# Filling the table of sums during the preparation, from ScalarE's queue

## The chip, the cores and the metric

The kernel runs on one core of a Trainium2 chip. The metric is device time in microseconds (us) of one execution, lower is better; a time is given as the median of several executions. The engines named below are PE (TensorE, matmuls; PEld is its weight load), DVE (VectorE), ACT (ScalarE), POOL (GpSimd) and SP (SyncE). SP, ACT and POOL can issue transfers, which 16 DMA engines carry out.

## What is computed

The kernel computes one block of a graph network over 6250 nodes of 512 features and 100,000 edges sorted by destination. Only the first of its three parts, graph attention, is touched here.

```
def _L0_gnn_ref(feat, src, dst, W_src, b_src, W_dst, b_dst, W_val, b_val, attn_l, attn_r):
    feat_src = (feat @ W_src + b_src).reshape(N, HEADS, OUT_FEATS)
    feat_dst = (feat @ W_dst + b_dst).reshape(N, HEADS, OUT_FEATS)
    feat_v = (feat @ W_val + b_val).reshape(N, HEADS, OUT_FEATS)
    el = jnp.einsum('nhf,hf->nh', feat_src, attn_l)
    er = jnp.einsum('nhf,hf->nh', feat_dst, attn_r)
    e = el[src] + er[dst]
    e = jnp.where(e >= 0, e, NEG_SLOPE * e)
    e_max = jax.ops.segment_max(e, dst, num_segments=N)
    ...
    exp_e = jnp.exp(e - e_max[dst])
    denom = jax.ops.segment_sum(exp_e, dst, num_segments=N)
    a = exp_e / jnp.maximum(denom[dst], 1e-16)
    msg = feat_v[src] * a[:, :, None]
    rst = jax.ops.segment_sum(msg, dst, num_segments=N)
    ...
xn = _layernorm(x, axis=-1)
x = x + _L0_gnn_ref(xn, src, dst, ...) + _L0_mix_ref(xn[None], ...)[0]
x = x + _L0_ffn_ref(_layernorm(x, axis=-1)[None], ...)[0]
```

## The kernel before

`build` runs stages one after another: `prep_weights`, `prep_edges`, `project_nodes`, `edge_attention`, two merges, then linear attention and a mixture of experts. Each stage is a `Stage` scope: it allocates its tiles and semaphores, holds one block of code for each engine, and ends when every engine has come to the end of its part; then POOL clears the stage's semaphores and all engines meet at a barrier (lines 101 to 103). In a block each engine runs its instructions in the order written; semaphores order the engines among each other. An instruction that issues a transfer is done when the transfer is issued, and the transfer raises a semaphore by 16 when it has landed.

`prep_weights` loads the weights on SP's queue. The first six loads (`W_src`, `W_dst`, the two attention vectors and two biases) raise `loaded`; DVE waits for all six (line 186) and folds the attention vectors into the weights, ten pairs of multiply and reduce (lines 188 to 204). The value weights follow on the same queue. ACT has no work in this stage. `prep_edges` loads the destinations (line 526), turns them into numbers, ranks and penalties on DVE and PE, fills the table `er_edge` with zeros (line 529) and stores two tables (lines 532 and 534). ACT has none there either.

`project_nodes` goes over the 49 tiles of 128 nodes in seven macros of seven tiles (`over_macros`: macros 0 and 1, a loop over 2 to 5, and macro 6). For a tile, DVE normalizes x, PE transposes it, ACT copies the transposed tile from PSUM (`pn_xT`, line 342), PE multiplies it by the value weights (line 491), DVE adds the bias (lines 450 and 451), and SP stores `xnT`, `vtab` and `ertab` (lines 272 to 276). Beside that, each macro prepares the next one: SP loads its x (line 261), DVE searches for the group of edges in which each node begins, POOL gathers those groups' destinations (`pn_row`, line 296, with indices `pn_gi`), and ACT counts in them by `Sign` with an accumulator (`count_edges`, line 328), between its copies. POOL scatters the finished `er` values (line 307).

The table of sums is `acc` in HBM: one row of AW = 528 floats for each of the 6272 padded nodes, 128 rows of padding and 200 rows for the edges' groups. `edge_attention` later adds into it, so it must be filled before: 520 zeros and 8 times -1e30 in every row. In this kernel DVE writes such a row into the tile `pn_blank` at the start of `project_nodes` (lines 360 and 361); SP issues three transfers for the last 328 rows after the loads of macro 0 (lines 280 to 282), and one transfer for the 896 rows of each macro, behind the loads of the next macro and ahead of the stores of its own (line 267). At the end SP waits for all ten (line 284).

Of the kernel before, what the change touches and what calls it, by code (L numbers as in the profile page):

```python
# [32 lines left out]
P = 128  # L33
KC = D // P
TM = 7
# [71 lines left out]
def bc(ap, shape):  # L107
    return ap.to_broadcast(list(shape))
# [24 lines left out]
def prep_weights(nc, C, dram):  # L133

    with Stage(nc) as ctx:
# [20 lines left out]
        def _(pool):  # L156
# [20 lines left out]
            pool.wait_ge(const, 5)  # L177

        @block.vector
        def _(dve):  # L180

            nc.vector.memset(C["pair"][:, :], 0.0).then_inc(paired, 1)
            dve.wait_ge(paired, 1)
# [25 lines left out]
def project_nodes(nc, C, dram):  # L209
# [4 lines left out]
    with Stage(nc) as ctx:  # L214
# [17 lines left out]
        at = fixed(ctx, nc, "pn_at", [P, 2, TM], I32)  # L232
        blank = fixed(ctx, nc, "pn_blank", [P, AW])
        pT = [psum(ctx, nc, f"pn_pT{i}") for i in range(2)]
# [6 lines left out]

        (blanks, blanked, numbered, searched, measured, v, rooted, counted, normed, turned, kept, projected, biased, passed, passed_p,
         passed_v, edged) = sems(ctx, nc, "pn", "blanks blanked numbered searched measured v rooted counted normed turned kept projected biased "
                                         "passed passedp passedv edged")
# [10 lines left out]
        def _(sp):  # L255
# [7 lines left out]
            def macro(m, q, u, more=True):  # L263
                if more:
                    load(*next_of(m, q, u))

                sp.dma_start(acc_macros[m], bc(blank[:, :].unsqueeze(1), [P, TM, AW])).then_inc(blanked, 16)
                for j in range(TM):
                    n = m * TM + j
                    sp.wait_ge(kept, n + 1 + 2)  # L270
                    hold(sp, passed)
                    sp.dma_start(dram["xnT"][m, :, :, j * P:(j + 1) * P], xT[:, j, :, :]).then_inc(t_stored[j], 16)
                    sp.wait_ge(biased, n + 1 + 2)
                    hold(sp, passed)
                    sp.dma_start(v_rows[n], vr[:, j, :, :].rearrange("p a w -> p (a w)")[:, 0:VW]).then_inc(v_stored[j], 16)
                    sp.dma_start(er_rows[n], vr[:, j, 1, VH - H:VH]).then_inc(v_stored[j], 16)
            acc_macros = dram["acc"][0:NP, :].rearrange("(m j p) w -> m p j w", j=TM, p=P)
            load(0, 0, 0)
            sp.wait_ge(blanks, 2)
            sp.dma_start(dram["acc"][NP:NP + P, :], blank[:, :]).then_inc(blanked, 16)  # L280
            sp.dma_start(dram["acc"][NP + P:NP + P + GH, :], blank[0:GH, :]).then_inc(blanked, 16)
            sp.dma_start(dram["acc"][NP + P + GH:NP + P + NG, :], blank[0:GH, :]).then_inc(blanked, 16)
            over_macros(sp, macro, more=False)
            sp.wait_ge(blanked, 16 * (NM + 3))
            for j in range(TM):
# [73 lines left out]
        def _(dve):  # L359
            nc.vector.memset(blank[:, 0:D + H], 0.0).then_inc(blanks, 1)  # L360
            nc.vector.memset(blank[:, D + H:AW], LOW).then_inc(blanks, 1)
            dve.sem_inc(biased, 2)
# [1768 lines left out]
def build(nc, dram):  # L2131
    with ExitStack() as ctx:
# [10 lines left out]
        with ExitStack() as edges:  # L2143
# [5 lines left out]
            C["general"] = fixed(edges, nc, "c_general", [1, 1], I32)  # L2149
            with ExitStack() as nodes:  # L2150
                C["wval"] = fixed(nodes, nc, "c_wval", [P, KC, D + 2 * H])
                C["vbias"] = fixed(nodes, nc, "c_vbias", [P, D + 2 * H])
                C["begin"] = fixed(nodes, nc, "c_begin", [P, NG])
                prep_weights(nc, C, dram)
                prep_edges(nc, C, dram)
                project_nodes(nc, C, dram)
# [59 lines left out]
```

## Time and profile before

| | us |
|---|---|
| three runs | 3169.17, 3172.02, 3177.62 |
| median | 3172.02 |
| the profiled execution | 3175.47 |
| its span, first to last instruction | 3173.9 |
| `prep_weights` and `prep_edges` in it | 0 to 47.4 |
| `project_nodes` in it | 47.4 to 334.2 |

The profile is that of one execution. Its times run from the first instruction; a row of the timeline gives start and duration of an instruction, and in brackets how long its engine was idle before it and what ended that. PE is busy 80% of the span, DVE 55%, POOL 38%, ACT 26%. The stages differ in what limits them, so the rows below are taken from the stages that the change touches. The DMA share is the mean busy share of the 16 DMA engines, and PEclk the granted clock of TensorE in parts of full speed (1.00 is 2.4 GHz, 0.50 is 1.2 GHz).

### The profile page before, as it was taken

The page shows a single profiled execution, that of the slowest core. Times are in us where ns is not written, and L with a number is a line of the kernel's source. Part 1 is how long each engine was busy: PE and PEld are TensorE (multiplying, and loading weights), DVE is VectorE, ACT ScalarE, POOL GpSimd, SP SyncE. Part 2 cuts the span into 40 slices and gives each one's busy share as a digit, 9 for nine tenths or more (in the row PEclk, how much of TensorE's full clock was granted, in tenths as well). Part 3 has the DMA queues.
Part 4 walks back from the last instruction along what each step waited for, and adds up shares of the span by engine and source line. Part 5 has one row for each costly group of instructions (what it writes and reads, how often), then busy time and mean ns, then how long its engine had stood idle before and what let it go on. Part 6 is the DMA issues. An engine that isn't in the chain of part 4 may idle for free. (4 is left out here: it accounts for less than half of the span.)

```text
span 3173.9 us, 37230 instructions
## 1 busy us (share of the span) xinstructions
PE 2530.6 (80%) x11752; PEld 1926.0 (61%) x11752; DVE 1755.2 (55%) x2938; ACT 836.7 (26%) x1670; POOL 1218.6 (38%) x1197
## 2 busy tenths in 40 slices
PE   1889288888888888847999978999987900899997
PEld 1667155565555556536988965666656900677776
DVE  5655277777777777742222135667785310555554
ACT  1342011111111111103333323222211200555554
POOL 1432677777777777700000000000000056354444
PEclk9989599999999999968999989999996555999999
DMA  6677588888888888817244011333334244788886
GB/s 224 211 270 237 167 259 259 257 256 261 259 262 260 259 260 258 248 44 252 87 131 153 0 49 42 112 104 104 92 111 150 70 157 181 183 172 169 173 172 103
DMA packets 260167, 556.89 MB, mean 175 GB/s; under 512 B 45983, under 2 KB 85535, under 8 KB 259108
## 3 DMA queue, kind: packets, MB, share of 16 engines
q0 software_dynamic: 107232, 328.65, 38.4%
q1 hardware_dynamic: 152772, 226.26, 21.7%
q8 instruction: 79, 1.29, 0.2%
q14 instruction: 84, 0.69, 0.1%
HBM read 363.94 MB, written 191.02 MB: 175 GB/s over the span
## 5 line engine op out<-in xcount | busy, mean ns | idle before, releaser
L733 POOL DMA_INDIRECT ea_rows<-vtab,ea_ix x784 | 762.6, 973 | 238.8 <-issue 233.7
L917 PE MATMUL ea_pn<-ea_rows,ea_hot 128*97 128x264 f32 x1568 | 513.0, 410 | 144.0 <-DVE ea_rows L807 137.2
L918 PE MATMUL ea_px<-ea_rows,ea_hot 128*97 128x264 f32 x1568 | 503.2, 404 | 0.0
L807 DVE TENSOR_TENSOR ea_rows<-ea_rows,ea_pb 128x2048 f32<-128x2048 f32 x196 | 445.6, 2273 | 1.7
L917 PEld LDWEIGHTS ea_pn<-ea_rows,ea_hot 128*97 128x97 f32 x1568 | 259.1, 173 | 257.5 <-DVE ea_rows L807 169.0
L918 PEld LDWEIGHTS ea_px<-ea_rows,ea_hot 128*97 128x97 f32 x1568 | 270.9, 173 | 102.5 <-issue 16.3
L1973 POOL DMA_INDIRECT out_dram<-ex_y,ex_to x128 | 216.3, 1690 | 258.1 <-DVE ex_y L2062 229.3
L861 ACT ACTIVATE ea_sums<-ea_pn 97x264 f32<-97x264 f32 x196 | 76.5, 390 | 606.7 <-PE ea_px L918 606.6
L491 PE MATMUL pn_pV<-c_wval,pn_xT 128*128 128x264 f32 x784 | 197.5, 409 | 34.7 <-ACT pn_xT L342 34.7
L1488 POOL DMA_DIRECT2D out_dram<-qr_x x49 | 26.5, 541 | 501.1 <-DVE qr_x L1584 501.1
L2095 PE MATMUL ex_ph<-ex_xTs,ex_w1s 128*128 128x512 f32 x768 | 196.5, 407 | 15.8 <-DVE ex_y L2062 11.8
L2110 PE MATMUL ex_py<-ex_w2s,ex_hTs 128*128 128x512 f32 x768 | 199.5, 405 | 5.9 <-ACT ex_y L2014 4.3
L1646 PE MATMUL qr_pq<-qr_xTs,qr_wqs 128*128 128x448 f32 x672 | 163.8, 397 | 38.1 <-DVE qr_xTs L1560 38.0
L491 PEld LDWEIGHTS pn_pV<-c_wval,pn_xT 128*128 128x128 f32 x784 | 155.1, 203 | 63.3 <-ACT pn_xT L342 36.6
L2082 PE MATMUL ex_pT<-c_ident,ex_x 128*128 128x128 f32 x512 | 68.2, 278 | 155.7 <-DMA ex_x<-xe 155.7
L1646 PEld LDWEIGHTS qr_pq<-qr_xTs,qr_wqs 128*128 128x128 f32 x672 | 132.0, 203 | 89.8 <-issue 56.7
L2095 PEld LDWEIGHTS ex_ph<-ex_xTs,ex_w1s 128*128 128x128 f32 x768 | 146.2, 194 | 48.9 <-issue 19.0
L1258 DVE TENSOR_SCALAR ks_nrm<-ks_pq 128x8 f32<-128x8 f32 x49 | 8.1, 166 | 299.6 <-PE ks_pq L1341 299.6
L2110 PEld LDWEIGHTS ex_py<-ex_w2s,ex_hTs 128*128 128x128 f32 x768 | 136.6, 188 | 56.2 <-ACT ex_y L2014 19.3
L1320 PE MATMUL ks_pk<-ks_xTs,ks_wks 128*128 128x448 f32 x672 | 141.2, 371 | 31.9 <-DVE ks_xTs L1243 31.9
L1847 POOL DMA_INDIRECT xe<-rt_x,rt_at x98 | 95.4, 974 | 176.9 <-DVE rt_at L1835 147.3
L2082 PEld LDWEIGHTS ex_pT<-c_ident,ex_x 128*128 128x128 f32 x512 | 61.8, 144 | 165.4 <-DMA ex_x<-xe 156.8
(320 smaller groups left out, 4096.9 us busy)
## 6 DMA issues: line engine op xcount, KB each, us to landing
acc<-ea_sums SPq DMA_DIRECT2D x196, 198.0 KB
xe<-ks_blank POOLq DMA_DIRECT2D x8, 4128.0 KB
ex_x<-xe SPq DMA_DIRECT2D x32, 1032.0 KB
acc<-pn_blank SPq DMA_DIRECT2D x7, 1848.0 KB
qr_ac<-acc SPq DMA_DIRECT2D x49, 264.0 KB
vtab<-pn_v SPq DMA_DIRECT2D x49, 260.0 KB, 3.2
pn_x<-in_x SPq DMA_DIRECT2D x49, 256.0 KB, 7.5
xnT<-pn_xT SPq DMA_DIRECT2D x49, 256.0 KB, 3.8
```

The costliest lines, as they stand in the source:

```text
L491: last = nc.tensor.matmul(pV[s][half][:, 0:VH], xT[:, j, k, :], C["wval"][:, k, half * VH:(half + 1) * VH], start=(k == 0), stop=(k == KC ...
L733: pool.indirect_dma_start(out=rows[:, q, t, 0:VW], out_offset=None, in_=dram["vtab"], in_offset=bass.IndirectOffsetOnAxis(ap=ix[:, q, t:t ...
L807: nc.vector.tensor_tensor(part, part, bc(weight.unsqueeze(3), [P, GT, H, HF]), ALU.mult).then_inc(scaled, 1)
L917: nc.tensor.matmul(pn[g % 2][0:WR + 1, 0:VH], hot[:, g % 2, s, :], rows[:, q, t, 0:VH], start=(s == 0), stop=(s == GT - 1))
L918: last = nc.tensor.matmul(px[g % 2][0:WR + 1, 0:VH], hot[:, g % 2, s, :], rows[:, q, t, VH:AW], start=(s == 0), stop=(s == GT - 1))
L1320: last = nc.tensor.matmul(pk[c % 2][:, 0:HW], wks[:, a, k, kk * P:(kk + 1) * P], xTs[:, q, b, k, hf * HW:(hf + 1) * HW], start=(k == 0 and ...
L1646: last = nc.tensor.matmul(pq[c % 2][:, 0:HW], wqs[:, a, k, kk * P:(kk + 1) * P], xTs[:, hf, b, k, :], start=(k == 0 and i == 0), stop=(k = ...
L1847: pool.indirect_dma_start(out=dram["xe"], out_offset=bass.IndirectOffsetOnAxis(ap=at[:, kk, n:n + 1], axis=0), in_=xs[:, n, :], in_offset= ...
L1973: pool.indirect_dma_start(out=dram["out"], out_offset=bass.IndirectOffsetOnAxis(ap=to[:, c, t:t + 1], axis=0), in_=ys[:, q, t, :], in_offs ...
L2082: last = nc.tensor.transpose(pT[k][:, t * P:(t + 1) * P], xs[:, q, t, k * P:(k + 1) * P], C["ident"][:, :])
L2095: last = nc.tensor.matmul(ph[f][:, :], w1s[:, w, a, k * FF + f * P:k * FF + (f + 1) * P], xTs[:, q, b, k, :], start=(k == 0 and i == 0), s ...
L2110: last = nc.tensor.matmul(py[t % 2][:, :], hTs[:, q, a, f, t * P:(t + 1) * P], w2s[:, w, b, f * D:(f + 1) * D], start=(f == 0 and i == 0), ...
```

## The change

The row of zeros becomes a tile `c_acc_row` in the scope `nodes` that encloses the first three stages. DVE fills it as its first work in `prep_weights`. ACT, in a block of its own there, issues the three small transfers as soon as the row is there, waits for the six loads that DVE waits for too, and issues the seven large ones. SP no longer issues any of them; its wait at the end of `project_nodes` stays and looks at the new semaphore. Since the semaphores must live over three stages, `nodes` becomes a `Stage`, with a clearing of its own and a barrier after `project_nodes`.

```
+        @block.scalar
+        def _(act):
+
+            act.wait_ge(C["acc_ready"], 2)
+            acc_macros = dram["acc"][0:NP, :].rearrange("(m j p) w -> m p j w", j=TM, p=P)
+            act.dma_start(dram["acc"][NP:NP + P, :], C["acc_row"][:, :]).then_inc(C["acc_blanked"], 16)
+            act.dma_start(dram["acc"][NP + P:NP + P + GH, :], C["acc_row"][0:GH, :]).then_inc(C["acc_blanked"], 16)
+            act.dma_start(dram["acc"][NP + P + GH:NP + P + NG, :], C["acc_row"][0:GH, :]).then_inc(C["acc_blanked"], 16)
+            act.wait_ge(loaded, 6 * 16)
+            for m in range(NM):
+                act.dma_start(acc_macros[m], bc(C["acc_row"][:, :].unsqueeze(1), [P, TM, AW])).then_inc(C["acc_blanked"], 16)
+
         @block.vector
         def _(dve):
 
+            nc.vector.memset(C["acc_row"][:, 0:D + H], 0.0).then_inc(C["acc_ready"], 1)
+            nc.vector.memset(C["acc_row"][:, D + H:AW], LOW).then_inc(C["acc_ready"], 1)
...
-                sp.dma_start(acc_macros[m], bc(blank[:, :].unsqueeze(1), [P, TM, AW])).then_inc(blanked, 16)
...
-            sp.wait_ge(blanks, 2)
-            sp.dma_start(dram["acc"][NP:NP + P, :], blank[:, :]).then_inc(blanked, 16)
-            sp.dma_start(dram["acc"][NP + P:NP + P + GH, :], blank[0:GH, :]).then_inc(blanked, 16)
-            sp.dma_start(dram["acc"][NP + P + GH:NP + P + NG, :], blank[0:GH, :]).then_inc(blanked, 16)
             over_macros(sp, macro, more=False)
-            sp.wait_ge(blanked, 16 * (NM + 3))
+            sp.wait_ge(C["acc_blanked"], 16 * (NM + 3))
...
-            nc.vector.memset(blank[:, 0:D + H], 0.0).then_inc(blanks, 1)
-            nc.vector.memset(blank[:, D + H:AW], LOW).then_inc(blanks, 1)
             dve.sem_inc(biased, 2)
...
-            with ExitStack() as nodes:
+            with Stage(nc) as nodes:
+                C["acc_ready"], C["acc_blanked"] = sems(nodes, nc, "acc", "ready blanked")
+                C["acc_row"] = fixed(nodes, nc, "c_acc_row", [P, AW])
```

The instructions of an engine in program order show what moves. A row names line, operation, output and inputs, the shape, and the semaphores waited for (by the name under which each was first taken). ACT at the start of the program, before (its first instructions are those of `project_nodes`) and now:

```order
L317 UNCONDITIONAL_BRANCH [waits barrier_Pool_Activation_PE_DVE_SP_release]
L333 ACT_TABLE_LOAD
L333 ACTIVATE pn_mom<-pn_mom 128x7 [waits pn_v]
L328 ACTIVATE pn_seen,pn_count<-pn_row,pn_edge 128x512 [waits pn_fe0,pn_edged]
L328 ACTIVATE pn_seen,pn_count<-pn_row,pn_edge 128x512
```

```order
L179 UNCONDITIONAL_BRANCH [waits barrier_Pool_Activation_PE_DVE_SP_release]
L184 DMA acc<-c_acc_row 128x528 [waits acc_ready]
L185 DMA acc<-c_acc_row 100x528
L186 DMA acc<-c_acc_row 100x528
L189 DMA acc<-c_acc_row 128x7x528 [waits pw_loaded]
L189 DMA acc<-c_acc_row 128x7x528 x6
L135 UNCONDITIONAL_BRANCH
L324 UNCONDITIONAL_BRANCH [waits barrier_Pool_Activation_PE_DVE_SP_release]
L340 ACT_TABLE_LOAD
L340 ACTIVATE pn_mom<-pn_mom 128x7 [waits pn_v]
```

ACT now has ten transfers to issue in `prep_weights`, and its branch at line 135, the end of that block, stands behind them. SP at the start of `project_nodes`, before and now:

```order
L254 UNCONDITIONAL_BRANCH [waits barrier_Pool_Activation_PE_DVE_SP_release]
L261 DMA pn_x<-in_x 128x512 [waits pn_turned] x7
L280 DMA acc<-pn_blank 128x528 [waits pn_blanks]
L281 DMA acc<-pn_blank 100x528
L282 DMA acc<-pn_blank 100x528
L261 DMA pn_x<-in_x 128x512 [waits pn_turned] x7
L267 DMA acc<-pn_blank 128x7x528
L272 DMA xnT<-pn_xT 512x1x128 [waits pn_kept]
L275 DMA vtab<-pn_v 128x520 [waits pn_biased]
```

```order
L267 UNCONDITIONAL_BRANCH [waits barrier_Pool_Activation_PE_DVE_SP_release]
L274 DMA pn_x<-in_x 128x512 [waits pn_turned] x14
L284 DMA xnT<-pn_xT 512x1x128 [waits pn_kept]
L287 DMA vtab<-pn_v 128x520 [waits pn_biased]
L288 DMA ertab<-pn_v 128x8
```

The loads of the first two macros now follow each other, and the first store stands right behind them. POOL between `project_nodes` and `edge_attention` (line 102 is the clearing of a stage's semaphores), before and now:

```order
L307 DMA er_edge<-pn_v,pn_at 102400x8 [waits pn_biased] x6
L214 UNCONDITIONAL_BRANCH [waits pn_es4,pn_es3,pn_es5,pn_es2,pn_es6,pn_es1,pn_es0]
L102 ISA [waits barrier_Pool_Activation_PE_DVE_SP_gather]
L722 UNCONDITIONAL_BRANCH [waits barrier_Pool_Activation_PE_DVE_SP_gather]
L742 IOTA ea_num 100x2
```

```order
L314 DMA er_edge<-pn_v,pn_at 102400x8 [waits pn_biased] x6
L228 UNCONDITIONAL_BRANCH [waits pn_es4,pn_es3,pn_es5,pn_es2,pn_es6,pn_es1,pn_es0]
L102 ISA [waits barrier_Pool_Activation_PE_DVE_SP_gather] x2
L727 UNCONDITIONAL_BRANCH [waits barrier_Pool_Activation_PE_DVE_SP_gather]
L747 IOTA ea_num 100x2
```

There is a second clearing, each behind a meeting of all engines.

## Rows read from the trace of the kernel before

**Rows 1.** DMA issues: output<-input, queue, count, KB of each.

```profile
acc<-pn_blank SPq DMA_DIRECT2D x7, 1848.0 KB
...
acc<-pn_blank SPq DMA_DIRECT2D x2, 206.2 KB
...
acc<-pn_blank SPq DMA_DIRECT2D x1, 264.0 KB
```

**Rows 2.** Windows of the preparation: engines' busy us, then PEclk, DMA share, GB/s.

```profile
0.00:13.00 13.00, 0.00 (x0) 0.00 (x0) 0.39 (x3) 0.00 (x0) 2.17 (x14) 1.00 0.81 273
13.00:20.00 7.00, 0.00 (x0) 0.00 (x0) 6.07 (x10) 0.00 (x0) 0.00 (x0) 1.00 0.34 131
20.00:28.00 8.00, 0.00 (x0) 0.00 (x0) 6.88 (x11) 0.00 (x0) 0.00 (x0) 1.00 0.00 0
28.00:34.00 6.00, 0.00 (x0) 0.00 (x0) 0.59 (x1) 0.00 (x0) 0.00 (x0) 1.00 0.68 215
34.00:42.00 8.00, 1.63 (x8) 1.19 (x9) 7.58 (x17) 0.00 (x0) 0.00 (x0) 1.00 0.93 367
42.00:47.40 5.40, 2.99 (x16) 2.25 (x15) 4.19 (x10) 0.00 (x0) 0.00 (x0) 1.00 0.36 128
```

**Rows 3.** A window of the projection's start, while the first fill runs.

```profile
66.00:68.00 2.00, 0.00 (x0) 0.00 (x0) 0.00 (x0) 2.00 (x7) 0.00 (x0) 1.00 1.03 411
```

**Rows 4.** Timeline of DVE in the preparation: start, duration, instruction, idle before it.

```profile
13.76 0.69 DVE L193 TENSOR_TENSOR pw_prod<-pw_wsrc,pw_rows 128x512 f32<-128x512 f32 x1 [12.21 <-DMA pw_rows<-in_b_dst]
...
28.20 0.59 DVE L540 MEMSET pe_nil<- 128x640 f32 x1 [1.15 <-PEq L103]
34.21 0.69 DVE L542 CAST pe_dst<-pe_ints 100x1024 f32<-100x1024 int32 x1 [5.41 <-DMA pe_ints<-in_dst_before]
...
45.59 0.91 DVE L580 TENSOR_SCALAR c_first<-pe_pt,c_orderly 128x400 f32<-128x400 f32 x1
```

**Rows 5.** Waits of SP's queue in the preparation: us in total, times, longest.

```profile
SPq L501 <- DMA pen<-pe_pen: 4.1, 1, 4.1
```

**Rows 6.** Timelines of POOL, ACT, SP and PE at the start of the third macro.

```profile
151.63 0.99 POOL L296 DMA_INDIRECT pn_row<-dst_f,pn_gi  x1 [0.30 <-issue]
...
155.78 0.72 ACT L328 ACTIVATE pn_seen<-pn_row,pn_edge 128x512 f32<-128x512 f32 x1 [8.83 <-DMA pn_row<-dst_f,pn_gi]
...
155.86 0.43 SPq L267 DMA_DIRECT2D acc<-pn_blank  x1
...
157.83 5.51 PE L491 MATMUL pn_pV<-c_wval,pn_xT 128*128 128x264 f32 x16 [3.25 <-ACT pn_xT L342]
```

**Rows 7.** Timeline of SP's issues: a store before, then the second macro.

```profile
85.95 0.33 SPq L275 DMA_DIRECT2D vtab<-pn_v  x1
...
112.72 4.22 SPq L261 DMA_DIRECT2D pn_x<-in_x  x7
116.99 0.61 SPq L267 DMA_DIRECT2D acc<-pn_blank  x1
...
119.96 5.59 SPq L275 DMA_DIRECT2D vtab<-pn_v  x1
```

**Rows 8.** Timeline of PE: its stalls in the second and sixth macros.

```profile
122.28 6.54 PE L491 MATMUL pn_pV<-c_wval,pn_xT 128*128 128x264 f32 x16 [5.40 <-ACT pn_xT L342]
...
269.28 6.43 PE L491 MATMUL pn_pV<-c_wval,pn_xT 128*128 128x264 f32 x16 [4.96 <-ACT pn_xT L342]
```

**Rows 9.** Timelines of SP and PE at the start of the seventh macro.

```profile
298.18 0.40 SPq L267 DMA_DIRECT2D acc<-pn_blank  x1
...
301.88 3.73 PE L491 MATMUL pn_pV<-c_wval,pn_xT 128*128 128x264 f32 x16
```

**Rows 10.** Timelines of DVE, POOL and ACT at the projection's start; the 49 gathers' landing.

```profile
48.02 0.49 DVE L360 MEMSET pn_blank<- 128x520 f32 x1 [1.53 <-PEq L103]
...
54.84 1.17 POOL L296 DMA_INDIRECT pn_row<-dst_f,pn_gi  x1 [7.22 <-DVE pn_gi L384]
...
61.30 0.72 ACT L328 ACTIVATE pn_seen<-pn_row,pn_edge 128x512 f32<-128x512 f32 x1 [1.94 <-DMA pn_row<-dst_f,pn_gi]
...
DMA to landing us min/median/max: 3.9/6.6/7.8
```

More of the change, by code:

```diff
@@ L232, in project_nodes @@
         at = fixed(ctx, nc, "pn_at", [P, 2, TM], I32)
-        blank = fixed(ctx, nc, "pn_blank", [P, AW])
         pT = [psum(ctx, nc, f"pn_pT{i}") for i in range(2)]
@@ L240, in project_nodes @@
         fetched = sems(ctx, nc, "pn", " ".join(f"fe{j}" for j in range(TM)))
-        (blanks, blanked, numbered, searched, measured, v, rooted, counted, normed, turned, kept, projected, biased, passed, passed_p,
-         passed_v, edged) = sems(ctx, nc, "pn", "blanks blanked numbered searched measured v rooted counted normed turned kept projected biased "
+        (numbered, searched, measured, v, rooted, counted, normed, turned, kept, projected, biased, passed, passed_p,
+         passed_v, edged) = sems(ctx, nc, "pn", "numbered searched measured v rooted counted normed turned kept projected biased "
                                          "passed passedp passedv edged")
@@ L276, in macro @@
                     sp.dma_start(er_rows[n], vr[:, j, 1, VH - H:VH]).then_inc(v_stored[j], 16)
-            acc_macros = dram["acc"][0:NP, :].rearrange("(m j p) w -> m p j w", j=TM, p=P)
             load(0, 0, 0)
-            sp.wait_ge(blanks, 2)
-            sp.dma_start(dram["acc"][NP:NP + P, :], blank[:, :]).then_inc(blanked, 16)
-            sp.dma_start(dram["acc"][NP + P:NP + P + GH, :], blank[0:GH, :]).then_inc(blanked, 16)
-            sp.dma_start(dram["acc"][NP + P + GH:NP + P + NG, :], blank[0:GH, :]).then_inc(blanked, 16)
             over_macros(sp, macro, more=False)
-            sp.wait_ge(blanked, 16 * (NM + 3))
+            sp.wait_ge(C["acc_blanked"], 16 * (NM + 3))
             for j in range(TM):
```

## The prediction

> **What bounds the kernel now.** The issues come first: the table of sums, `acc`, is filled by seven transfers of 1848 KB and three small ones, all from SP [rows 1]. That is 12,936 KB, or 13.25 MB, and 676 KB, or 0.69 MB. No transfer in the profile is issued by ScalarE (ACT). Next come the windows, which tell what room the DMA engines have. They move 273 GB/s while the weights load, and nothing at all from 20 to 28 us, when DVE folds the attention vectors into the weights. During `prep_edges` their share is 0.68, 0.93 and 0.36 [rows 2]. While the first fill runs they reach 411 GB/s [rows 3]. So an idle stretch of 8 us is there, with a weaker one on each side. But the fill needs 13.25 MB / 0.41 = 32.3 us of all engines.
>
> The timeline of the preparation says what its length hangs on. DVE waits 12.21 us for the weight rows and folds from 13.76 to 27.05; `prep_edges` begins for it at 28.20, where it waits for the loads until 34.21 and then computes until 46.50 [rows 4]. SP waits 4.1 us for the last store of that stage [rows 5], and the windows show transfers into the last 5.4 us before the projection [rows 2]. So this stage is bound by arithmetic and transfers nearly at once. The stages are a chain with barriers, and what is lost here is lost at the end of the program.
>
> In the projection the reader should look at how each round of seven tiles (a macro) begins. In the third macro POOL issues the first gather at 151.63, ACT gets it at 155.78 after a wait of 8.83 us, PE stalls 3.25 us and then needs 5.51 us for 16 records that take 3.73 elsewhere [rows 9]. The fill of this macro is issued at 155.86, when the gather has landed [rows 6]. In the second macro, too, the fill stands behind seven loads of x in the same queue. SP is held by it (one store takes 5.59 us to issue, otherwise 0.33) [rows 7], but the stalls of PE that follow come from ACT's gathers, not from those stores [rows 8]. In the seventh macro, which has no gathers to wait for, the fill goes out at 298.18 and PE keeps its 3.73 us with no wait noted [rows 9]. So where it stands now, the fill is nearly hidden.
>
> **The change part by part.**
> *Three small fills at the start.* ACT issues them after two memsets on DVE (about 0.6 us, the larger 0.49 [rows 10], under the 12.21 us that DVE waits anyway). They run beside the weight loads. 0.69 MB at 273 GB/s is 2.5 us, at 367 it is 1.9: **+2.0 us**, on the path, as DVE's first fold waits for these loads. Bounds 0 and 2.5.
>
> *Seven fills after the weight loads.* ACT waits for the same semaphore as DVE, so they start near 13.8 + 2.0 = 15.8. What else moves from 13 to 47.4 us is 0.92 + 0 + 1.29 + 2.94 + 0.69 = 5.84 MB [rows 2], some 5.6 of it after 13.8. With the fill that makes 18.85 MB, or 46.0 us at 0.41 MB/us, and so 61.8. Before, 0.36 of the last 5.4 us, at about two thirds of the full share, puts the last transfer near 45.1, and the next stage began 2.3 us later, at 47.4. If all the fill is done before the projection, this stage begins at 64.1: **+16.7 us**, the first 2.0 included. The low end is a queue that shares evenly and an ACT that isn't held. Then the 4.92 MB of `prep_edges` take 24 us at half of 410 GB/s, from 31 to 55, and the next stage begins at 57.3, 10 us later; some 2 MB of fill spill into the projection and may cost it 1. The high end is an ACT that is held as SP was [rows 7]: its block ends when the last fill is issued, and a block ends for all engines together. With one fill (4.6 us) still to move, that is 15.8 + 6 x 4.6 = 43.4, then 1.2 us of barrier, 6.0 us to the landing of the loads as before, 3 us more for sharing, 12.3 us of arithmetic and 1 us of barrier: 67, or +20; with slower sharing 22. The held store is the nearest row, so I stay in the upper half, at 16.7.
>
> On ACT's queue nothing is behind these instructions in `prep_edges`, where ACT has no work; but at the end of the preparation's block everybody waits for it.
>
> *What the projection gets back.* Two memsets that open DVE's work there leave: **-0.6**. Its first gather is issued at 54.84 and used at 61.30, 6.46 us later, beside loads and small fills; the fastest of the 49 takes 3.9 [rows 10]. Up to 2.5 come back; I take **-1.0**, since the loads stay. In the later macros **0**, by [rows 6]. From the other side: the five stalls at the start of macros two to six (5.40, 3.25, 4.24, 4.54, 4.96: first and last in [rows 8]) are 22.4 us, and the slower records behind them (6.54, 5.51, 6.55, 6.60 and 6.43 in place of 3.73) 13 more, together 35; the row at 155.86 speaks against that. SP's held issues cost nothing, so sparing them gives nothing.
>
> The Trainium skill ("DMA: Bandwidth & Descriptors", section "Issuing engines are not separate DMA queues") says that transfers started by different engines run on the same 16 DMA engines and interleave, and that a second issuing engine saves only the time of issuing. By that rule the move shifts the 32.3 us without shortening them, and gives back at most SP's held issues. The trace agrees as far as it goes (POOL's gather takes 6.46 us beside SP's loads, not 3.9); it has no transfer from ACT.
>
> *One more semaphore clear and barrier* after the projection, as the enclosing scope becomes a stage. A whole change of stage costs DVE 1.15 us [rows 4]; this is a part of one: **+0.5** (0 to 1.2).
>
> **Sum:** 16.7 - 0.6 - 1.0 + 0.5 = +15.6 us. The profiled execution took 3175.5 us (span 3173.9), so 3191 on its own base; it lies 3.5 above the median of 3172.0, and on the median the forecast is 3187.6, so 3188.
>
> **The rivals.**
> *Even sharing.* ACT isn't held and SP's transfers get half: +10 and 1 for the spill in place of 16.7, so 3182. For it: the gather that shares takes 6.46 and not 3.9 us, a good half more. Against: a store of SP's was held 5.59 us with one fill ahead. The same page of the Trainium skill, section "Queues, rings and completion order", has this rule: each DMA engine goes round the queues that have work, a packet at a time. The trace of two queues bears it out roughly; no run shows ACT's.
>
> *The fill gives way.* SP's transfers keep their pace and the fill takes only idle engine time: 8 us from 20 to 28, over half of 15.8 to 20, a third of `prep_edges`, some 17 us of the 32; the rest runs beside the start of the projection, where it slows the gathers by 1 to 4 us. With 2 for the small fills and 1 given back: 3175 to 3177, no change. For it: the first small gathers land though deep queues stand beside them. Against: nothing in the trace puts one queue ahead of another.
>
> *ACT is held until the end.* The fill first, then `prep_edges`: +20 to +24, so 3195. For it: 5.59 us for one issue. Against: one fill and a store got in before that.
>
> *Faster.* The stalls of the projection are the fill's doing after all, through DMA engines that are done early with their loads of x and take the fill up while others still carry the gather. If the first gather of macros two to six lands some 2 us sooner, PE's stalls shrink below the 3.25 us after which its records were slow, and most of the 35 us come back: 3188 - 35 = 3153. It decides at a stall of about 3 us. Against: [rows 6].
>
> **How the numbers follow.** Forecast 0.42 (3184 to 3193), even sharing 0.15, fill gives way 0.18, ACT held 0.17, faster 0.08. A measurement here tells 0.3%, 9.5 us, from no change. Forecast and ACT held lie above it, and half of even sharing: slower 0.67, same 0.25, faster 0.08. The range from 3176 to 3198 holds forecast, even sharing, ACT held and about half of the case in which the fill gives way.
>
> **What the profile after would show.** Right: a DMA share near 1 and about 400 GB/s from 16 to 60 us; the first fold near 15.8; the first cast of `prep_edges` later than 34.2; DVE's first work in the projection near 64, not 48.0 [rows 10]; PE's stalls of 3 to 5 us in macros two to six unchanged, and SP's stores issued in 0.35 us there without gain. Wrong: if the casts start at 36 and the projection at 50, or if the stalls of PE are gone.

## The result, and the profile after

The changed kernel takes 3201.35 us (median of 4, 3197.05 to 3206.09) against 3173.82 (median of 4, 3169.17 to 3177.62) for the kernel before on the same chip: a ratio of 1.0088 with a 95% interval of 1.0067 to 1.0108. It is slower, as forecast, but by 27.5 us and not by 16, and so outside the range. The profiled spans are 3199.1 and 3173.9.

The span's 25.2 us divide like this. The projection's first load is issued at 70.75 instead of 47.68: **+23.07**. From there to the first load of `edge_attention` it is 287.02 us instead of 286.57: +0.45. The untouched rest takes 1.7 more, which is less than the runs of before differ among themselves. So the loss lies in the preparation, all but 2 us of it.

ACT's timeline (start, duration of the issue, transfer), where [rows 1] had SP:

```profile
1.67 0.40 ACTq L184 DMA_DIRECT2D acc<-c_acc_row  x1
2.12 0.61 ACTq L185 DMA_DIRECT2D acc<-c_acc_row  x1
2.75 0.29 ACTq L186 DMA_DIRECT2D acc<-c_acc_row  x1
16.71 23.91 ACTq L189 DMA_DIRECT2D acc<-c_acc_row  x7
```

The last row is to be read with its duration: seven issues hold ACT for 23.91 us, to 40.62. What DVE makes of that stands in its timeline, to be laid beside [rows 4, 10]:

```profile
16.71 0.69 DVE L207 TENSOR_TENSOR pw_prod<-pw_wsrc,pw_rows 128x512 f32<-128x512 f32 x1 [14.59 <-DMA pw_rows<-in_b_dst]
...
41.70 0.59 DVE L545 MEMSET pe_nil<- 128x640 f32 x1 [11.71 <-PEq L103]
53.47 0.69 DVE L547 CAST pe_dst<-pe_ints 100x1024 f32<-100x1024 int32 x1 [11.17 <-DMA pe_ints<-in_dst_before]
...
64.85 0.91 DVE L585 TENSOR_SCALAR c_first<-pe_pt,c_orderly 128x400 f32<-128x400 f32 x1
70.73 0.19 DVE L458 TENSOR_SCALAR pn_edge<-pn_ids 128x49 f32<-128x49 f32 x1 [4.97 <-POOL pn_ids L317]
```

The first fold is 2.95 us late. DVE then waits 11.71 us at the barrier between the stages (before 1.15) and 11.17 for the integers (before 5.41). Its arithmetic takes the same 12.3 us and ends at 65.76, and then it waits 4.97 us more for the stage to end (before 1.53). SP's timeline and its waits show what for:

```profile
41.49 1.58 SPq L531 DMA_DIRECT2D pe_ints<-in_dst  x2
43.13 2.88 SPq L531 DMA_DIRECT2D pe_ints<-in_dst_before  x2
46.05 1.45 SPq L534 DMA_DIRECT2D er_edge<-pe_nil  x1
...
61.13 0.29 SPq L539 DMA_DIRECT2D pen<-pe_pen  x1
```

```profile
SPq L541 <- DMA er_edge<-pe_nil: 4.3, 1, 4.3
SPq L506 <- DMA pen<-pe_pen: 3.5, 1, 3.5
```

```profile
L541 SPq EVENT_SEMAPHORE  x1: 17/17/17, 65.7 to 65.7; - x1
...
L506 SPq COMPARE_BRANCH  x1: 38/38/38, 69.3 to 69.3; - x1
```

The last two rows say when these waits end. SP waits first for the fill of `er_edge`, issued 15 us earlier, until 65.7, and then for the stores of the two tables, of which `pen` is the later, until 69.3, which is 3.5 us after DVE's end: transfers, not arithmetic, end the stage. In the kernel before, too, the store of `pen` was the last to land [rows 5]. The windows (engines' busy us, PEclk, DMA share, GB/s) answer to [rows 2]:

```profile
13.00:16.70 3.70, 0.00 (x0) 0.00 (x0) 0.00 (x0) 0.00 (x0) 0.00 (x0) 1.00 0.91 274
16.70:44.00 27.30, 0.00 (x0) 0.00 (x0) 13.53 (x21) 0.00 (x0) 0.00 (x0) 1.00 1.04 386
44.00:50.00 6.00, 0.00 (x0) 0.00 (x0) 0.00 (x0) 0.00 (x0) 0.00 (x0) 1.00 1.02 347
50.00:62.00 12.00, 2.37 (x12) 1.92 (x13) 8.28 (x22) 0.00 (x0) 0.00 (x0) 1.00 1.03 403
62.00:70.00 8.00, 2.27 (x12) 1.51 (x10) 3.50 (x5) 0.00 (x0) 0.00 (x0) 1.00 0.49 174
```

From 16.7 to 62 us the DMA share stands above 1, so by this measure the engines have no room left. The stage ends with a weak tail: within the last window the share is 0.65, 0.62 and 0.59 up to 68 us, and 0.08 from 68 to 70.

In the projection the stalls of PE are what they were [rows 8]; here are those of the second and sixth macros:

```profile
145.68 6.18 PE L496 MATMUL pn_pV<-c_wval,pn_xT 128*128 128x264 f32 x16 [5.01 <-ACT pn_xT L349]
...
292.84 6.00 PE L496 MATMUL pn_pV<-c_wval,pn_xT 128*128 128x264 f32 x16 [4.52 <-ACT pn_xT L349]
```

### The profile page after: what moved, and what is told of

Its sections match the earlier page's. It is cut to its first block and busy times, and to the rows that moved or that the text cites. A ratio compares the mean times of both kernels' runs of the same rounds, so it can differ in the third digit from the quotient of the medians.

```text
span 3199.1 us, 37235 instructions
## 1 busy us (share of the span) xinstructions
PE 2527.1 (79%) x11752; PEld 1923.8 (60%) x11752; DVE 1755.2 (55%) x2938; ACT 837.3 (26%) x1670; POOL 1222.3 (38%) x1197
## 5 line engine op out<-in xcount | busy, mean ns | idle before, releaser
L2100 PE MATMUL ex_ph<-ex_xTs,ex_w1s 128*128 128x512 f32 x768 | 196.2, 406 | 15.9 <-DVE ex_y L2067 11.8
L2115 PEld LDWEIGHTS ex_py<-ex_w2s,ex_hTs 128*128 128x128 f32 x768 | 136.6, 188 | 56.4 <-ACT ex_y L2019 19.7
L2087 PEld LDWEIGHTS ex_pT<-c_ident,ex_x 128*128 128x128 f32 x512 | 62.2, 145 | 165.2 <-DMA ex_x<-xe 156.7
```

The lines of the kernel that those rows point to most:

```text
L2087: last = nc.tensor.transpose(pT[k][:, t * P:(t + 1) * P], xs[:, q, t, k * P:(k + 1) * P], C["ident"][:, :])
L2100: last = nc.tensor.matmul(ph[f][:, :], w1s[:, w, a, k * FF + f * P:k * FF + (f + 1) * P], xTs[:, q, b, k, :], start=(k == 0 and i == 0), s ...
L2115: last = nc.tensor.matmul(py[t % 2][:, :], hTs[:, q, a, f, t * P:(t + 1) * P], w2s[:, w, b, f * D:(f + 1) * D], start=(f == 0 and i == 0), ...
```

## The experiments

Three questions were put. Was the fill hidden where it stood, and what do its parts cost in the preparation (e1 to e5)? What makes the preparation 6.4 us longer than the prediction's sum: ACT's held block, or the transfers (e6, e7, e9, e12)? And if the fill does not set the stalls of the projection, what does (e8, e10, e11)? The table has for each run the ratio to the kernel before, the time over it (ratio less 1, times the median of before in that session), and how much later than in the profile of before the projection's first load is issued.

| run | ratio (95% interval) | us over before | start of the projection, us |
|---|---|---|---|
| changed kernel | 1.0088 (1.0067 to 1.0108) | +27.9 | +23.1 |
| e1_nolarge | 0.9993 (0.9981 to 1.0005) | -2.2 | +0.1 |
| e2_small | 1.0010 (0.9999 to 1.0021) | +3.2 | +3.3 |
| e3_two | 1.0008 (0.9998 to 1.0017) | +2.5 | 0.0 |
| e4_seven | 1.0062 (1.0045 to 1.0079) | +19.7 | +18.4 |
| e5_four | 1.0030 (1.0019 to 1.0041) | +9.5 | +5.5 |
| e6_early | 1.0075 (1.0058 to 1.0092) | +23.8 | +22.5 |
| e7_pool | 1.0097 (1.0081 to 1.0114) | +30.7 | +27.6 |
| e9_wide | 1.0077 (1.0057 to 1.0096) | +24.4 | +21.3 |
| e12_both | 1.0075 (1.0054 to 1.0095) | +23.8 | +22.2 |
| e8_look | 0.9948 (0.9932 to 0.9965) | -16.5 | +1.2 |
| e10_best | 0.9922 (0.9906 to 0.9937) | -24.7 | -2.4 |
| e11_best2 | 0.9926 (0.9906 to 0.9946) | -23.5 | -2.5 |

Up to e12_both the two columns agree within 5 us, so most of the time is lost where the profile shows it; the start comes from one profile, the time from several executions.

### The fill left out where it stood: e1_nolarge

The kernel before without the seven large fills; the first 6272 rows of the table stay unfilled.

```
-                sp.dma_start(acc_macros[m], bc(blank[:, :].unsqueeze(1), [P, TM, AW])).then_inc(blanked, 16)
...
-            sp.wait_ge(blanked, 16 * (NM + 3))
+            sp.wait_ge(blanked, 16 * 3)
```

> The kernel before without the seven large fills: the first 6272 rows of the table of sums are not filled, all else is as before. Theory A (the fill is hidden in the projection, whose stalls come from the gathers that stand beside the loads of x): 3169 to 3174 against 3173.8, PE's stalls at the start of macros two to six still 3 to 5 us each. Theory B (the fill lengthens the gathers, and the stalls are its doing): 3140 to 3160, stalls under 2 us, and 3.73 us for the 16 records behind them.

The whole of the seven transfers is worth -2.2 us, with an interval from -6 to +1.6. The projection takes 284.2 us instead of 286.6, and PE's stalls at the start of macros two to six are 5.97, 3.42, 3.60, 3.63 and 4.38 us instead of 5.40, 3.25, 4.24, 4.54 and 4.96. Those of the second and sixth macros, beside [rows 8]:

```profile
122.71 5.32 PE L490 MATMUL pn_pV<-c_wval,pn_xT 128*128 128x264 f32 x16 [5.97 <-ACT pn_xT L341]
...
266.73 6.69 PE L490 MATMUL pn_pV<-c_wval,pn_xT 128*128 128x264 f32 x16 [4.38 <-ACT pn_xT L341]
```

So the large fills were hidden in the projection, and the stalls are not their doing. A move could win next to nothing there.

### The small and the large fills apart: e2_small, e4_seven

The changed kernel with only the three small fills on ACT (the large ones back with SP in the projection), and with only the seven large ones.

```
 e2_small: -                act.dma_start(acc_macros[m], ...)     (ACT, prep_weights)
           +                sp.dma_start(acc_macros[m], ...)      (SP, each macro)
 e4_seven: -            act.dma_start(dram["acc"][NP:NP + P, :], ...)      (and the two others)
           +            sp.dma_start(dram["acc"][NP:NP + P, :], ...)       (SP, start of the projection)
```

> Of the change only the three small fills (0.69 MB) on ACT's queue beside the weight loads; the seven large ones stay with SP in the projection. Theory A (they delay the loads by what they move): first fold at 16.5 to 16.8 against 13.76, the projection begins 3 us later, the time 3175 to 3178. Theory B (the first fold is late because of something else in the change, such as the larger issue times on SP): first fold under 15, time 3173 to 3175.

> Of the change only the seven large fills on ACT's queue; the three small ones stay with SP at the start of the projection. Theory A (costs add up: small 3, large 20): first fold at 13.8, ACT's issues take some 24 us, the next stage begins near 38.7, the projection near 67.5, time 3194 to 3198. Theory B (the small fills are what pushes the rest over): projection before 60, time under 3188.

The small ones alone delay the first fold as in the changed kernel, by 2.93 us, and that goes through to the projection's start. DVE's timeline in e2_small:

```profile
16.69 0.69 DVE L204 TENSOR_TENSOR pw_prod<-pw_wsrc,pw_rows 128x512 f32<-128x512 f32 x1 [14.57 <-DMA pw_rows<-in_b_dst]
```

So 0.69 MB beside the weight loads cost 3 us, 1 more than forecast. (It is the first fold that decides between the theories: the time, 3174.61, lies in B's range, just under A's.) In e4_seven the first fold is at 13.03, and ACT is held just as long:

```profile
13.09 23.95 ACTq L186 DMA_DIRECT2D acc<-c_acc_row  x7
```

The projection starts at 66.07, 1.4 us before theory A's 67.5, and the time, 3189.23, lies below its 3194 to 3198. The small fills' 3.3 and the large ones' 18.4 us make 21.7 of the changed kernel's 23.1: the costs add up, but for 1.4 us.

### Two and four large fills: e3_two, e5_four

```
-            for m in range(NM):
+            for m in range(2):            # e3_two; e5_four: range(2, 6); no small fills on ACT
                 act.dma_start(acc_macros[m], ...)
```

> Two large fills (3.78 MB) on ACT's queue once the weight rows have landed, which is about the idle stretch of the DMA engines there; five large and the three small ones stay with SP in the projection. Theory A (what costs is only what does not fit into the idle stretch, because ACT's held issue keeps the block open and the loads of the next stage wait): ACT's two issues take 1 to 2 us, the next stage begins within 1 us of 28.2, the projection within 2 us of 48, time 3172 to 3177. Theory B (each byte of fill in the preparation costs its time, 20 us for seven): two cost 6 us, the projection begins near 54, time 3179 to 3182.

> The changed kernel with four of the seven large fills from ScalarE's queue in prep_weights (macros 2 to 5, 7.57 MB); the three others and the three small ones stay with SP in the projection, as before. Run e4_seven showed seven issues of ScalarE ending at 13.5, 14.2, 18.1, 22.7, 27.5, 32.3 and 37.0 us: from the third on, each ends when about two transfers are left. Theory A (the cost is the held block, plus what is still queued when prep_edges loads its integers): the fourth issue ends near 23, before the stage's own work ends near 27, so nothing is held; about 5 us of fill is left at 28, the cast of prep_edges' integers comes 3 to 5 us late, and the projection starts at 50 to 53 instead of 47.7: +2 to +5 us. Theory B (the prediction's sum, in which the stage's transfers fill every idle stretch of the DMA engines): 18.85 MB less the three large and three small fills is 12.5 MB, 30 us at 0.41 MB/us, and fits the stage: 0 us. Theory C (the cost goes by bytes, 18 us for seven as e4_seven measured): +10 us.

In both runs the other fills stay with SP in the projection. Two fit into the idle 8 us of [rows 2] and hold nobody; they are issued at the same point as the seven. ACT in e3_two:

```profile
13.73 1.06 ACTq L186 DMA_DIRECT2D acc<-c_acc_row  x2
```

Four are issued by 23.57 and hold nobody either, yet the projection starts 5.5 us late. They started at 14.1, and at 4.8 us apiece some 5 us of them are still to move when SP asks for the integers, which then take longer to issue and to land. SP and DVE in e5_four:

```profile
28.28 1.60 SPq L534 DMA_DIRECT2D pe_ints<-in_dst  x2
29.93 2.96 SPq L534 DMA_DIRECT2D pe_ints<-in_dst_before  x2
...
39.37 0.69 DVE L550 CAST pe_dst<-pe_ints 100x1024 f32<-100x1024 int32 x1 [10.29 <-DMA pe_ints<-in_dst_before]
```

Theory A's "3 to 5 us" for the cast came out as 5.2. The total, +9.5 us, is over its 2 to 5 and near theory C's 10; the start of the projection, which the profile shows directly, is near A's upper end. The prediction's way of reckoning, in which the transfers fill every idle stretch, would have had it at nothing: what `prep_edges` moves can't be asked for before 28 us, so an idle stretch ahead of that is of use to the fill alone, and a fill that reaches past it delays what DVE waits for.

### The held block or the transfers: e6_early, e9_wide, e12_both

If the chain "ACT held, barrier, integers late, arithmetic" set the end, the integers must be had earlier. In e6_early SP loads them at the end of its loads in `prep_weights`:

```
             sp.dma_start(C["vbias"][:, 0:D], ...)
+            for a, name in enumerate(("dst", "dst_before")):
+                for hf in range(2):
+                    sp.dma_start(C["ints"][:, a, hf, :], ...).then_inc(C["ints_loaded"], 16)
             sp.wait_ge(wv_loaded, 16 * (KC + 1))
...
```

The tile of the integers moves to the scope `nodes` for that, and the loads in `prep_edges` go.

> The changed kernel, whole, but SP issues the four loads of integers of prep_edges (0.8 MB) at the end of its own loads in prep_weights, ahead of ScalarE's large fills; nothing else is moved. Theory A (a chain: the block of prep_weights is held until ScalarE's issues end near 41, and only then can prep_edges ask for its integers, which wait 11.2 us behind two large fills): the cast comes at 42 to 43 instead of 53.5, DVE ends near 55, then the er_edge fill and the two tables drain until 62 to 65; the projection starts at 63 to 66 instead of 70.8, and the whole is 5 to 8 us shorter than the changed kernel, 3193 to 3197. Theory B (the bytes alone set it, whatever the order): the projection starts at 70 to 71 as in the changed kernel, 3200 to 3202.

The first half of theory A came nearly true, the second fell. The cast is at 44.74 instead of 53.47, with no wait for the integers (it was to be at 42 to 43; ACT's seven issues now take 26.23 us, to 43.15); but the projection starts at 70.22 instead of 70.75, and the ratio is not to be told from the changed kernel's. The cast, then SP's waits and windows of e6_early, which show that SP waits for transfers instead:

```profile
44.74 0.63 DVE L546 CAST pe_dst<-c_ints 100x1024 f32<-100x1024 int32 x1
```

```profile
SPq L540 <- DMA er_edge<-pe_nil: 11.8, 1, 11.8
...
SPq L509 <- DMA pen<-pe_pen: 4.3, 1, 4.3
```

```profile
60.00:62.00 2.00, 0.00 (x0) 0.00 (x0) 0.00 (x0) 0.00 (x0) 0.00 (x0) 1.00 0.66 257
62.00:64.00 2.00, 0.00 (x0) 0.00 (x0) 0.00 (x0) 0.00 (x0) 0.00 (x0) 1.00 0.65 252
64.00:66.00 2.00, 0.00 (x0) 0.00 (x0) 0.00 (x0) 0.00 (x0) 0.00 (x0) 1.00 0.66 251
66.00:68.00 2.00, 0.00 (x0) 0.00 (x0) 0.00 (x0) 0.00 (x0) 0.00 (x0) 1.00 0.51 187
```

For 7.5 us nothing but transfers runs, at two thirds of the engines. The share points to transfers that are dealt to only some of them. Six of this stage's have 100 partitions, which e9_wide splits, all else as in the changed kernel:

```
-                    sp.dma_start(ints[:, a, hf, :], ...)
+                    for g in (slice(0, 96), slice(96, GH)):
+                        sp.dma_start(ints[g, a, hf, :], ...)          (dst_f and pen likewise)
```

> The changed kernel, whole, but each transfer of prep_edges that has 100 partitions (four loads of integers, the stores of dst_f and pen) is split into 96 and 4 partitions, so that the larger part can be dealt to all 16 DMA engines. In the changed kernel, and in run e6_early, the DMA share stands at 0.62 to 0.66 for the last 6 to 7.5 us before the projection, at 194 to 259 GB/s, 10 of 16 engines being 0.625. Theory A (the engines that carry the 100-partition transfers finish last, and that tail is the part of the 23.1 us that the prediction's 0.41 MB/us for all bytes missed): the share stays near 1 until 63 to 65, er_edge's wait of 4.3 us goes, DVE ends near 65 as before and becomes the bound; the projection starts at 66.5 to 68.5 instead of 70.8, 2 to 4 us less than the changed kernel. Theory B (the tail is something else, the er_edge transfer itself or the writes behind it): a share of 0.6 again and a start at 70 to 72.

The tail shrinks (windows of e9_wide):

```profile
62.00:64.00 2.00, 1.80 (x10) 1.72 (x10) 1.88 (x10) 0.00 (x0) 0.00 (x0) 1.00 0.85 301
64.00:66.00 2.00, 1.45 (x9) 1.09 (x8) 1.73 (x3) 0.00 (x0) 0.00 (x0) 1.00 0.60 184
66.00:68.00 2.00, 0.46 (x3) 0.15 (x1) 1.42 (x2) 0.00 (x0) 0.00 (x0) 1.00 0.02 6
```

SP's wait for `er_edge` is 0.6 us, that for the tables 2.6 us, and the transfers are through shortly after 66. That speaks for an uneven deal as part of the tail. The Trainium skill ("DMA: Bandwidth & Descriptors", section "Why a DMA increments its semaphore by 16 and not by 1") says that a transfer uses the largest number of engines up to 16 that divides the outer sizes of both its sides: 10 for 100 partitions, 16 for 96. The shares of 0.62 to 0.66 agree with ten of sixteen. So do the sixteen steps by which the transfer of `er_edge` raises its semaphore: in the changed kernel six of them come from 62.2 to 62.4 us and ten from 64.6 to 65.7, in e9_wide all sixteen from 62.1 to 64.2 with no such gap. The start moved only to 68.94, as the other chain now ends last: eight loads of integers in place of four took SP 9.0 us to issue (the changed kernel's 4.5), the cast came at 55.11 and DVE ended at 67.41, after the last store had landed (66.9):

```profile
66.50 0.91 DVE L588 TENSOR_SCALAR c_first<-pe_pt,c_orderly 128x400 f32<-128x400 f32 x1
```

Each edit seemed to leave the other's chain. e12_both has the two together.

> The changed kernel, whole, with both edits at once: the integers of prep_edges loaded within prep_weights (e6_early, which alone moved the projection's start from 70.7 only to 70.2 us) and its 100-partition transfers split into 96 and 4 partitions (e9_wide, alone to 68.9). Theory A (two chains end nearly together: the integers' landing with the arithmetic behind it, ending near 66 to 67, and the transfers with their tail on ten engines, ending near 68; each edit alone leaves the other): with both, only the 18.85 MB are left, 16.7 + 18.85 / 0.39 to 0.40 = 63.8 to 65.0, 1 to 2.3 us later the projection starts: 65 to 67.5, 3 to 5.5 us before the changed kernel. Theory B (something else holds the start near 69): 68 to 71, no gain over e9_wide.

Theory A missed; the start is at 69.86, where theory B has it. DVE is through at 57.95, so arithmetic is out of the question, and SP waits 10.7 us for `er_edge` and 2.9 more for the tables. The windows show two losses, transfers at full share that move little while the split loads run (18 to 22 us), and a tail that is shorter but still there:

```profile
18.00:20.00 2.00, 0.00 (x0) 0.00 (x0) 1.97 (x4) 0.00 (x0) 0.00 (x0) 1.00 1.06 244
20.00:22.00 2.00, 0.00 (x0) 0.00 (x0) 1.93 (x4) 0.00 (x0) 0.00 (x0) 1.00 1.06 332
...
64.00:66.00 2.00, 0.00 (x0) 0.00 (x0) 0.00 (x0) 0.00 (x0) 0.00 (x0) 1.00 0.65 251
66.00:68.00 2.00, 0.00 (x0) 0.00 (x0) 0.00 (x0) 0.00 (x0) 0.00 (x0) 1.00 0.37 138
```

Here again six of the sixteen steps of `er_edge` come early, from 61.9 to 62.2 us, and ten from 65.2 to 65.5. Two of the small fills have 100 partitions too. In the changed kernel the first large fill lands in six steps at 23.0 to 23.1 us and ten at 24.5 to 24.8; in e4_seven, which lacks the small fills there, all sixteen come from 20.5 to 21.3. That speaks for small fills that set ten engines back by some 1.5 us; what makes up the rest of this last tail of some 3.5 us stays open.

What the three runs do show is that none of them brought the start below 68.9, and that in e6_early and e12_both, where DVE is done more than 10 us before, the transfers end the stage. No run keeps the seven fills and frees ACT, or POOL in its place. That the held block costs nothing beyond this is argued, from a DMA share above 1 while it lasts.

### Another issuing engine: e7_pool

```
-            act.dma_start(...)          (all ten, ACT's block)
+            pool.dma_start(...)         (all ten, POOL's block, ahead of its last wait)
```

> The changed kernel with all ten fills issued by GpSimd (POOL) in prep_weights instead of ScalarE, at the same two points (after the two memsets; after the stage's six loads). Theory A1 (the issuing engine is held only where its queue is ScalarE's): POOL's issues end soon after 17, the block ends near 31, prep_edges' loads share with some 9 MB of fill; projection at 58 to 65, +10 to +17 us. Theory A2 (POOL is held too, or takes longer to issue: the trace of before has 0.95 us for an indirect gather of 128 rows, which for 896 rows would be 6.7 us, 47 us for seven): the block ends at 41 to 64 and the projection starts at 70 to 90, +23 to +42 us. Theory B (the bytes alone): projection at 70 to 71, +23 to +28 us, whatever POOL's issues do.

POOL is not held by its issues, but its block is, by the `DRAIN` at its end, which takes 34.95 us (0.05 in the changed kernel). POOL's issues, that instruction, and DVE:

```profile
16.69 6.80 POOL L184 DMA_DIRECT2D acc<-c_acc_row  x7 [11.52 <-DMA pw_rows<-in_b_dst]
```

```profile
L135 POOLq DRAIN  x1: 34954/34954/34954, 19.5 to 19.5; - x1
```

```profile
55.42 0.59 DVE L541 MEMSET pe_nil<- 128x640 f32 x1 [25.70 <-PEq L103]
```

The `DRAIN` ends at 54.5, when the transfers have ended (share 0.45 from 52 to 54 us, 0.00 from 54 to 56). The next stage begins at 55.42 for DVE, which waits 25.7 us for that. Here fill and `prep_edges` follow each other with no overlap, and the projection starts at 75.32, 4.6 us later than in the changed kernel. By its numbers (block, start and total) this is A2's case, but not by A2's reason, since the issues were short. A1 fell, and B's "70 to 71, whatever POOL's issues do" missed by those 4.6 us: the order does count once it takes overlap away.

### What sets the stalls of the projection: e8_look, e10_best, e11_best2

In e8_look, the kernel before has POOL's gathers issued a macro earlier:

```
 def macro(m, q, u, more=True):
-    if more:
-        look(m + 1)
     pool.wait_ge(v, m * PLACED + PLACED)
     hold(pool, passed_p)
     for j in range(TM):
+        if more and j == TM - 1:
+            look(m + 2)
         ...
```

`look(1)` goes ahead of the first macro, and DVE waits for the stores of a macro's `er` rows before it searches the next.

> The kernel before, fills and all, in which POOL issues the gathers of macro m+2 ahead of its last scatter of macro m instead of those of m+1 at the start of macro m (one needless set of gathers at the end; VectorE waits for the stores of the rows before it searches the next macro). It tests what sets TensorE's stall of 3.3 to 5.4 us in each macro, which stayed (4.0 to 5.0) when the fills had left the projection and when seven of them were left out altogether. Theory A (the gathers are issued too late): the stalls fall under 3 us, records of 5 to 6.5 us before them go to 3.7, and the kernel is 20 to 35 us faster. Theory B (the transfers of the projection themselves, loads of x and stores, set the pace, fill or no fill): within 5 us of before.

PE's timeline in e8_look, in the third macro, is to be laid beside [rows 6] (stall 3.25, records 5.51):

```profile
153.73 3.83 PE L495 MATMUL pn_pV<-c_wval,pn_xT 128*128 128x264 f32 x16 [1.62 <-ACT pn_xT L344]
```

In macros two to six no stall is over 2.12 us, nearly all records take 3.83, and the projection takes 265.0 us instead of 286.6. By ratio that is 16.5 us, a little short of the 20 to 35 expected. So the stalls came from gathers issued too late, with the fills where they were.

e10_best adds the early integers of e6_early, where no fill stands in their way.

> The kernel before, fills where they were, with the two edits that gained by their traces: POOL's gathers a macro earlier (run e8_look, 0.9948) and the integers of prep_edges loaded within prep_weights (run e6_early). Where no fill stands in the preparation, the integers are there at the cast, which waited 5.4 us for them: the projection should start 4 to 5.5 us earlier, at 42 to 44. Both edits independent: ratio 0.992 to 0.9945, 18 to 26 us faster. If the start is still set by the er_edge fill and the tables (their 4.5 MB are issued only after 29), the gain of the second edit is under 2 us and the ratio 0.994 to 0.996.

24.7 us less than before, the best here. Of that the preparation gives 2.4 and not 4 to 5.5: the cast is at 28.67, 5.5 us earlier, and DVE done at 40.90, but it then waits 4.76 us for the transfers, again behind a tail of 0.62:

```profile
40.00:42.00 2.00, 0.00 (x0) 0.00 (x0) 0.89 (x2) 0.00 (x0) 0.00 (x0) 1.00 0.62 202
42.00:44.00 2.00, 0.00 (x0) 0.00 (x0) 0.00 (x0) 0.00 (x0) 0.00 (x0) 1.00 0.28 106
```

e11_best2 moves two large fills into the idle 8 us, as e3_two did.

> Run e10_best with two of the seven large fills on ScalarE's queue in prep_weights (as in run e3_two) and the rest with SP. If the fills were hidden in the projection only by the stalls that e8_look removed (its DMA share there is 0.77, before 0.68), two fewer should gain 1 to 5 us on e10_best. If they are hidden still, the ratio is that of e10_best, within 0.002; and where the integers, ahead of the fills, no longer leave the queue empty, er_edge may land up to 3 us later and cost that.

The ratio is that of e10_best within the intervals, which are too wide for a gain of 1 to 5 us; but in the profiles the projection takes 264.5 us against 264.1 in e10_best. So nothing speaks for a gain: with the stalls gone, these two fills are still hidden in the projection.

## Why the prediction was right and wrong

*The seven large fills, +16.7 with the small ones: the step that failed, by 6.4 us.* The bytes were right: 27.3 x 386 + 6 x 347 + 12 x 403 + 8 x 174 make 18.85 MB after 16.7 us, the very sum of the prediction. The step "46.0 us at 0.41 MB/us" was not. It took the rate of the best window [rows 3] for every stretch; measured were 51.6 us, 0.37 MB/us. By stretch that is 27.3 us for what 0.41 would do in 25.7 (386 GB/s while ACT's fills had the engines almost alone), 6.0 for 5.1 while the integers landed, 12.0 for 11.8, and 6.3 for 3.4 in the tail: 5.6 us more. With a start at 16.7 instead of 15.8, the last transfer comes at 68.3 instead of 61.8. The 2.3 us to the next stage were right. Such a tail stands in the trace of before as well: the share is 0.64 from 40 to 44 us there. The prediction even counted the last transfers of before [rows 2] at about two thirds of the full share, but let those of after run at the full 0.41.

*The rival "ACT is held".* Its mechanism is in the trace: 23.91 us of issues, a barrier at 41.7, integers at 53.5. Its forecast of 67 for that chain is near DVE's end at 65.76 plus a barrier, and its +20 to +24 even holds the measured 23.1. But e6_early took the integers and the arithmetic behind them out of that chain, and the start moved 0.5 us. So that chain was not what set the start, and the agreement of the number is luck. It ends 3.5 us before the last store has landed, and it matters only as the next bound (e9_wide). A start without the held block was not measured.

*The small fills.* +2.95 instead of +2.0, over the upper bound of 2.5, confirmed alone by e2_small.

*Gains in the projection, -1.6.* From the first load to the first value matmul it is 23.9 us instead of 25.1, so -1.2 came back. The step that named the gathers failed all the same: the first one takes 7.0 us from issue to use (77.14 to 84.14), not less than the 6.46 of [rows 10]. From there to the second macro's stall 1.9 was lost, with records of 5.52 us in place of 3.83. In the later macros the forecast of 0 was right, -0.65 measured, and e1_nolarge shows why.

*The clear and barrier, +0.5.* From POOL's last scatter of `er` to the first load of `edge_attention` it is 11.81 us instead of 11.43: +0.4.

*The faster case.* The fill was not what stalled PE (e1_nolarge). The stalls can be had back, as e8_look shows, but by earlier gathers, and they were worth 21.6 us of the projection and not 35.

*The sum.* 15.6 forecast, 25.2 in the spans: 6.4 from the preparation, 1.5 from the projection (+0.45 in place of -1.1), 1.7 from code that nobody touched.

*Even sharing, and the fill that gives way.* Both wanted an ACT that isn't held and a projection that starts by 58. Neither is what the trace shows.

## What to carry to other kernels

A large transfer that is hidden where it stands has little to win elsewhere (here 2.2 us, with an interval that includes 0), and an idle stretch of the DMA engines takes only what fits before the next transfers that somebody waits for: here two of seven. Price moved transfers by the rate of the stretch they go to, tails with few busy engines included, not by the best window. When two chains end within a few us of each other, taking one away shows which is last; here the conspicuous one, the integers and the arithmetic behind a queue held for 24 us, was not.

## What the runs showed of the hardware

ACT's issues of 1848 KB are taken at once for the first two (1.06 us in e3_two); in the changed kernel each from the third on ends when about two transfers are left to move, and the last four take 4.6 to 4.8 us apiece. The Trainium skill ("DMA: Bandwidth & Descriptors", section "Issuing engines are not separate DMA queues") says that a second issuing engine saves only the time of issuing, which is usually small. Here it isn't small: 23.9 us of ACT.

SP's issues are slow too while ACT's fills are still to move: 4.46 us for four loads of integers (before 1.42), 9.0 for eight in e9_wide, and 4.56 in e5_four, where ACT had issued its last 5 us earlier. POOL issued the same seven fills in 6.80 us without being held, but the `DRAIN` at the end of its block took 34.95 us, until they had landed.

The share of the DMA engines says little of their rate: at 1.06 they moved 244 GB/s in one window of e12_both, at 1.03 411 in [rows 3].
